# Layer 1 of a two-layer kernel: soft-MoE dispatch weights normalised with slots on partitions, then transposed

**Profiler page.** One profiled execution on the slowest core, in us unless ns is written; L12 is line 12 of the kernel. 1 busy time (PEld: TensorE's weight loads), 2 busy tenths in 40 slices (PEclk: granted clock), 3 DMA queues, 4 the chain that ended last, 5 costly groups with the idle time before them and its releaser, 6 DMA issues. The chain is left out here.

```text
span 695.9 us, 15001 instructions
## 1 busy us (share of the span) xinstructions
PE 629.3 (90%) x4107; PEld 519.6 (75%) x4108; DVE 467.7 (67%) x1550; ACT 367.2 (53%) x819; POOL 268.9 (39%) x542
## 2 busy tenths in 40 slices
PE   4499999999772999999788999999999999999995
PEld 3388889988661999999535677778777777787773
DVE  4799899998524455545346677777787777877642
ACT  3489888898531444444113554544455545454552
POOL 1434667676545211111244343433444434332201
PEclk9699999999895899999999999999999999999999
DMA  5171122111014777776000000000000000000000
GB/s 147 32 244 47 54 65 72 53 53 55 26 44 143 239 237 233 231 238 208 23 15 9 8 17 16 5 11 15 15 15 15 15 15 8 11 13 8 9 8 15
DMA packets 39170, 46.73 MB, mean 67 GB/s; under 512 B 5152, under 2 KB 30816, under 8 KB 39136
## 3 DMA queue, kind: packets, MB, share of 16 engines
q1 hardware_dynamic: 35232, 39.24, 17.7%
q0 software_dynamic: 3328, 6.82, 3.5%
q10 hardware_dynamic: 576, 0.26, 0.1%
HBM read 34.58 MB, written 7.80 MB: 61 GB/s over the span
## 5 line engine op out<-in xcount | busy, mean ns | idle before, releaser
L450 PE MATMUL banks<-xg_cols,w 128*128 128x128 f32 x624 | 78.4, 280 | 0.3 <-ACT xg_cols L484 0.3
L450 PEld LDWEIGHTS banks<-xg_cols,w 128*128 128x128 f32 x624 | 75.0, 197 | 0.6 <-issue 0.6
L477 ACT ACTIVATE gate<-banks,b_cols 128x128 f32<-128x128 f32 x156 | 44.5, 368 | 58.2 <-PE banks L450 58.2
L509 DVE SCALAR_TENSOR_TENSOR hidden<-banks,b_cols,gate 128x128 f32<-128x128 f32 x156 | 44.2, 345 | 44.9 <-ACT gate L477 35.4
L1529 PE MATMUL banks<-ffn_w,act_cols 128*128 128x128 f32 x512 | 66.2, 278 | 0.7 <-ACT act_cols L1680 0.7
L1529 PEld LDWEIGHTS banks<-ffn_w,act_cols 128*128 128x128 f32 x512 | 60.6, 192 | 7.9 <-issue 6.4
L1523 PE MATMUL banks<-slots_cols,ffn_w 128*128 128x512 f32 x128 | 64.1, 606 | 0.8 <-ACT slots_cols L1695 0.8
L535 POOL DMA_DIRECT2D xg<-sorted_x x40 | 21.8, 546 | 80.9 <-PE banks L459 62.6
L1680 ACT ACTIVATE act_cols<-banks 128x512 f32<-128x512 f32 x64 | 38.2, 597 | 28.0 <-PE banks L1523 28.0
L1746 POOL TENSOR_TENSOR rstd_b<-mean_var_b,eps 128x2 f32<-128x2 f32 x16 | 3.1, 195 | 105.5 <-DVE mean_var_b L1815 105.5
L634 PE MATMUL banks<-h_cols,cm_Wk_now 128*128 128x256 f32 x128 | 40.6, 399 | 2.5 <-ACT h_cols L834 1.8
(11 more groups left out here) (246 smaller groups left out, 1591.3 us busy)
## 6 DMA issues: line engine op xcount, KB each, us to landing
w<-w_dram SPq DMA_DIRECT2D x39, 512.0 KB, 4.2
xg<-sorted_x POOLq DMA_DIRECT2D x40, 64.0 KB, 3.8
sorted_y<-y_rows SPq DMA_DIRECT2D x39, 64.0 KB, 3.1
x_in_rows<-x_dram SPq DMA_DIRECT2D x16, 128.0 KB, 2.2
x_res<-x_dram SPq DMA_DIRECT2D x16, 128.0 KB, 2.3
xa<-normed SPq DMA_DIRECT2D x16, 128.0 KB, 2.2
out_dram<-final SPq DMA_DIRECT2D x16, 128.0 KB, 1.8
stage<-normed SPq DMA_DIRECT2D x14, 128.0 KB, 2.1
```

The source lines that it names most:

```text
L450: last = pe.matmul(bank(u, k, c * P, (c + 1) * P), w1[parity][u][:, lo:lo + P], xg_cols[u][:, :], start=True, stop=True)
L477: act.activation(gate[u][:, c, :], bank(u, 2, c * P, (c + 1) * P), ACT.Sigmoid, bias=b1_cols[:, bass.ds(e1 * GC + XC + c, 1)]).then_inc(ga ...
L509: last = dve.scalar_tensor_tensor(hidden[u][:, c, :], bank(u, 1, c * P, (c + 1) * P), b1_cols[:, bass.ds(e1 * GC + c, 1)], gate[u][:, c, : ...
```

**Timings so far.**

- time, median of 3 runs: 699.93 us (698.56 to 700.29)
- the profiled execution: span 695.9 us
- PE busy: 629.3 us, 90% of the span
- DVE (VectorE) busy: 467.7 us, 67%
- ACT (ScalarE) busy: 367.2 us, 53%
- POOL (GpSimd) busy: 268.9 us, 39%
- chain of work that ended last, by engine: PE 38%, DVE 8%, issue 2%, POOL 1%
- stretch 582.4 to 602.0 us, one step of layer 1: 19.60 us: PE 19.42, PEld 15.03, DVE 15.02, ACT 10.11, POOL 7.89 busy; granted clock 1.00

**Computes.**

```python
def _L1_attn_ref(x, ...):                 # linear attention, 16 heads
    q, k, v = split(x @ W_qkv); q = relu(rmsnorm(q)); k = relu(rmsnorm(k))
    kv = einsum('bhnd,bhne->bhde', k, v)
    out = einsum('bhnd,bhde->bhne', q, kv) / (einsum('bhnd,bhd->bhn', q, k.sum(2)) + EPS_DEN)
    return out @ W_out + b_out

def _L1_ffn_ref(x, gamma_x, gamma_slot, slot_embeds, w1, w2):
    xn = rms_norm(x, gamma_x); se = rms_norm(slot_embeds, gamma_slot)
    logits = jnp.einsum('bsd,etd->bset', xn, se)
    dispatch = jax.nn.softmax(logits, axis=1)                      # over the tokens
    slots = jnp.einsum('bsd,bset->betd', xn, dispatch)
    h = jax.nn.gelu(slots @ w1, approximate=False)
    processed = h @ w2
    combine = jax.nn.softmax(logits.reshape(b, s, e * t), axis=-1) # over the slots
    return jnp.einsum('bnd,bsn->bsd', processed.reshape(b, e * t, d), combine)

x = _layernorm(x + _L1_attn_ref(x, ...)); x = _layernorm(x + _L1_ffn_ref(x, ...))
```

**Patch.** The exponential is taken while slots are still on partitions: ScalarE reads the logits from banks 2 and 3, with minus the slot maximum as its bias, and sums each slot's weights as it goes (`slot_exps`, `slot_sums`), in two pairs of chunks, one ahead of the copy of the attention output (`att_cols`) and one behind it. VectorE divides them by their sums (`normalised_shares`), in two halves, the first ahead of part E's sum and statistics, the second behind them. TensorE transposes these shares, ScalarE copies them to `dispatch`, and the product with `xn` as the stationary operand gives the slots directly as columns in bank 4. For the token maximum, VectorE first takes the maximum over the four chunks of slots (`chunk_peak`), TensorE transposes two 128x128 bf16 blocks of it, and VectorE reduces those. In TensorE's stream the mixing product now stands ahead of the token shift and the slot product; the transposes of `slots_n`, the transpose of the slot maximum and the rank-4 product are gone. Buffers, semaphores, two memsets of a column of ones and counts of waits that follow from this are left out below.

```diff
...
@@ -1533,9 +1532,7 @@
                     if f:
                         keep_busy(2)
                         pe.wait_ge(S["xn_ready"][uf], nf * NT + NT)
-                        if b:
-                            pe.wait_ge(S["slots_n_ready"][ub], nb + 1)
-                        turn(banks[:, 4, :], xn, uf, "xn_turned")
+                        turn(banks[:, 5, :], xn, uf, "xn_turned")
@@ -1543,34 +1540,20 @@
                             last = pe.matmul(banks[:, j, 0:3 * D], cols[ua][:, j * P:(j + 1) * P], w_qkv[:, :],
                                              start=True, stop=True)
                         last.then_inc(S["qk_ready"][ua], 1)
-                    if b:
-                        pe.wait_ge(S["slots_n_ready"][ub], nb + 1)
-                        for s in range(SC):
-                            last = pe.transpose(banks[:, 6, s * P:(s + 1) * P], slots_n[ub][:, s, :], ident)
-                        last.then_inc(S["slots_turned"][ub], 1)
                     if f:
                         pe.wait_ge(S["xn_cols_ready"][uf], nf + 1)
                         if b:
                             pe.wait_ge(S["combine_ready"][ub], nb + 1)
                         for s in range(SC):
-
                             last = pe.matmul(by_slot(s), slot_cols[:, s * P:(s + 1) * P], xn_cols[uf][:, :],
                                              start=(s % 2 == 0), stop=False, skip_group_check=True)
-                            if s % 2:
-                                last.then_inc(S["by_slot_ready"][uf], 1)
+                        last.then_inc(S["by_slot_ready"][uf], 1)
                     if b:
                         pe.wait_ge(S["slots_cols_ready"][ub], nb + 1)
                         pe.wait_ge(mix_read, nb * 2 + ub + 1)
-                        hidden_chunks((0, 1))
-                    if f:
-                        keep_busy(1)
-                        pe.wait_ge(S["slot_peak_ready"][uf], nf * 2 + uf + 1)
-                        pe.transpose(peak_turned[0:SC, :], slot_peak[uf][:, :], ident_bf[:, :]
-                                     ).then_inc(S["slot_peak_turned"][uf], 1)
-                    if b:
-                        hidden_chunks((2,))
+                        hidden_chunks((0, 1, 2))
                     if a:
-                        keep_busy(2 if f else 4)
+                        keep_busy(3 if f else 4)
                         pe.wait_ge(S["q_rows_ready"][ua], na * NT + NT)
                         pe.wait_ge(S["k_rows_ready"][ua], na + 1)
                         pe.wait_ge(S["v_rows_ready"][ua], na + 1)
@@ -1591,15 +1574,11 @@
                                              start=True, stop=True)
                         last.then_inc(S["att_ready"][ua], 1)
                     if f:
-                        pe.wait_ge(S["slot_shift_ready"][uf], nf * 2 + uf + 1)
-                        pe.wait_ge(S["slot_logits_ready"][uf], nf * SC + SC)
+                        pe.wait_ge(S["chunk_peak_ready"][uf], nf * 2 + uf + 1)
                         for j in range(NT):
-                            for s in range(SC):
-                                last = pe.matmul(banks[:, 4 + j, s * P:(s + 1) * P],
-                                                 slot_logits[uf][:, s, j * P:(j + 1) * P], ident,
-                                                 is_transpose=True, start=(s == 0), stop=False,
-                                                 skip_group_check=True)
-                        last.then_inc(S["by_token_ready"][uf], 1)
+                            last = pe.transpose(peak_turned[:, j * P:(j + 1) * P],
+                                                chunk_peak[uf][:, j * P:(j + 1) * P], ident_bf[:, :])
+                        last.then_inc(S["chunk_peak_turned"][uf], 1)
@@ -1617,15 +1596,16 @@
                                              att_cols[ua][:, j * P:(j + 1) * P], w_out[:, :],
                                              start=True, stop=True)
                         last.then_inc(S["wout_ready"][ua], 1)
+                    if b:
+                        process((2, 3)).then_inc(S["proc_ready"][ub], 1)
                     if f:
+                        pe.wait_ge(S["shares_ready"][uf], nf * 2 + 2)
                         pe.wait_ge(S["token_peak_ready"][uf], nf + 1)
                         for j in range(NT):
-                            last = pe.matmul(banks[:, 4 + j, :], ones_bf[0:SC, :],
-                                             slot_shift[uf][:, :, :].rearrange("c s p -> c (s p)"),
-                                             start=False, stop=True, skip_group_check=True)
-                        last.then_inc(S["by_token_shifted"][uf], 1)
-                    if b:
-                        process((2, 3)).then_inc(S["proc_ready"][ub], 1)
+                            for s in range(SC):
+                                last = pe.transpose(banks[:, 4 + j, s * P:(s + 1) * P],
+                                                    slot_exps[uf][:, s, j * P:(j + 1) * P], ident)
+                        last.then_inc(S["shares_turned"][uf], 1)
                     ue, ne = at(2)
@@ -1638,19 +1618,6 @@
                             pe.wait_ge(wout_read, SEQ + 1)
                         pe.transpose(token_turned[0:NT, :], token_peak[uf][:, :], ident_bf[:, :]
                                      ).then_inc(S["token_peak_turned"][uf], 1)
-                        pe.wait_ge(S["dispatch_ready"][uf], nf * NT + NT)
-                        for s in range(SC):
-                            dst = banks[:, 4 + s // 2, P + (s % 2) * N129:P + (s % 2 + 1) * N129]
-                            for j in range(NT):
-                                last = pe.matmul(dst, dispatch[uf][:, j, s * P:(s + 1) * P], xn[uf][:, j, :],
-                                                 start=(j == 0), stop=(j == NT - 1))
-                        last.then_inc(S["slots_ready"][uf], 1)
-                        pe.wait_ge(S["token_shift_ready"][uf], nf + 1)
-                        shift = token_shift[uf][:, :, :].rearrange("c j p -> c (j p)")
-                        for s in range(SC):
-                            last = pe.matmul(by_slot(s), ones_bf[0:NT, :], shift,
-                                             start=False, stop=True, skip_group_check=True)
-                        last.then_inc(S["by_slot_shifted"][uf], 1)
@@ -1659,6 +1626,18 @@
                                                  combine[ub][:, s, j * P:(j + 1) * P], processed[ub][:, s, :],
                                                  start=(s == 0), stop=(s == SC - 1))
                         last.then_inc(S["mix_ready"][ub], 1)
+                    if f:
+                        pe.wait_ge(S["token_shift_ready"][uf], nf + 1)
+                        shift = token_shift[uf][:, :, :].rearrange("c j p -> c (j p)")
+                        for s in range(SC):
+                            last = pe.matmul(by_slot(s), ones_bf[0:NT, :], shift,
+                                             start=False, stop=True, skip_group_check=True)
+                        last.then_inc(S["by_slot_shifted"][uf], 1)
+                        pe.wait_ge(S["dispatch_ready"][uf], nf * NT + NT)
+                        for j in range(NT):
+                            last = pe.matmul(banks[:, 4, :], xn[uf][:, j, :], dispatch[uf][:, j, :],
+                                             start=(j == 0), stop=(j == NT - 1))
+                        last.then_inc(S["slots_ready"][uf], 1)
...
@@ -1680,9 +1659,17 @@
                             act.activation(act_cols[ub][:, c, :], banks[:, 6 + c % 2, :], ACT.Gelu
                                            ).then_inc(S["gelu_ready"][ub], 1)
 
+                    def slot_exponentials(chunks):
+                        act.wait_ge(S["slot_peak_ready"][uf], nf * 2 + uf + 1)
+                        act.wait_ge(S["chunk_peak_ready"][uf], nf * 2 + uf + 1)
+                        for s in chunks:
+                            act.activation(slot_exps[uf][:, s, :], by_slot(s), ACT.Exp,
+                                           bias=slot_peak[uf][:, s:s + 1], accum_out=slot_sums[uf][:, s:s + 1]
+                                           ).then_inc(S["slot_exps_ready"][uf], 1)
+
                     if f:
                         act.wait_ge(S["xn_turned"][uf], nf * 2 + uf + 1)
-                        act.activation(xn_cols[uf][:, :], banks[:, 4, 0:T], ACT.Identity, scale=gx_col[:, 0:1]
+                        act.activation(xn_cols[uf][:, :], banks[:, 5, 0:T], ACT.Identity, scale=gx_col[:, 0:1]
                                        ).then_inc(S["xn_cols_ready"][uf], 1)
                     if b:
-                        act.wait_ge(S["slots_turned"][ub], nb + 1)
-                        act.activation(slots_cols[ub][:, :], banks[:, 6, :], ACT.Identity, scale=gx_col[:, 0:1]
-                                       ).then_inc(S["slots_cols_ready"][ub], 1)
                         gelus((0, 1, 2))
```

(84 more changed lines are left out.)

**Effect.** Change in run time: +8.1%.

The kernel became slower: 755.77 us (median of four runs, 752.52 to 759.38) against 699.24 us, a ratio of 1.081 with a 95% interval of 1.079 to 1.084. Ten steps of layer 1 took 236.7 us in the trace after (from the turn of `xn`, TensorE's transpose that opens a step, at 413.15 us to the one at 649.87 us), 23.7 us each, against 19.7 us for the same ten before, 4.0 us more. All fourteen full steps took 331.0 us against 277.1 us, which is 54 of the 60 us between the two traces; the rest lies in the steps at the ends.

A forecast was written before the change was run, and what follows sets the result against it. TensorE bounds layer 1 before the change, busy 19.42 of 19.60 us; new waits add 2.5 to 3.8 us a step less what the chain makes up, say 3.3, so 46 us over fourteen steps plus a little outside: 748 us, range 724 to 764.

The forecast's parts named there:

- The direction: Whole kernel: slower by over 0.3%, chance 0.90; 0.03 within 0.3%, 0.07 faster.
- the main cause: Second half of the step: VectorE waits in order for ScalarE's exponentials, delaying `processed`; TensorE idles, about 3.3 us a step.
- the chain: Behind the last GELU: table load 1.28 us, exponentials 1.3 us, reciprocal and multiply about 1.0 us; part E's sum 2.9 us late.
- The first half of the step: No gain expected: TensorE still waits there for the scaled keys, which VectorE delivers as late as before.
- The two exponentials: ScalarE behind the table load: about 0.47 us each and 0.19 us for each sum, 1.3 us together.
- The order on TensorE: Token shift and slot product, formerly filling time ahead of the mixing product, now stand behind it; TensorE idles waiting for `processed`.
- The rival: ScalarE and VectorE slip the waits into slack; TensorE stays the bound, keeping 1.2 us a step: 682 us; chance faster 0.07.

**Why the prediction was right, and where it was not.**

The kernel was forecast to go from 699.9 to 748 us, in a range of 724 to 764 us; it took 755.8 us. The direction and the main cause were right; the waiting was sized too long, and the lower clock of TensorE behind it was not in the sum.

**The main cause: VectorE stands still for the new exponentials with other work behind it.** The forecast was that VectorE, which runs in order, would wait for a table load and two exponentials on ScalarE before it could do the first half of the shares, and that everything behind it on VectorE would come late: the sum and statistics of another sequence (part E) and `processed`, the copy of the slot MLP's output that the mixing product on TensorE waits for. The trace shows the wait, 1.07 us in a step, with the reciprocal and product of 0.8 us behind it, and part E's sum starting 1.88 us later in the step than before. With the first half of the shares moved behind part E's statistics and nothing else changed, the kernel took 706.7 us (1.010 times the time before, interval 1.008 to 1.012), so 49 of the 56 us hang on that place in VectorE's stream. With Identity in place of Exp there, which takes the table load out of the chain (and leaves no softmax), part E's sum started 1.15 us sooner, a step with the clock up was about 1.0 us shorter and the kernel took 729.5 us.

**What the forecast had not seen: TensorE's clock.** It let TensorE idle in the second half of the step and priced that at the length of the wait. In fact, TensorE did only transposes and waited for half of a stretch of 3.5 us, and behind it the granted clock stood near the half level, 1.2 GHz; the mixing product took up to 3.8 us instead of 2.05 us in 12 of 16 groups. The Trainium skill, page "TensorE: Matmul & The Clock Gate", section "HAM oscillation — how this bites in real kernels", says that a wait which comes back in every iteration can throttle the clock in every iteration, so that the cost is paid each time; the trace agrees for 12 of 16 mixing products, with 0.53 granted in the one measured closely, though the waits in the page's example are for a DMA and longer than any wait here. With unread products put into the waits the mixing product took 2.05 us again and the kernel 733.5 us: adding work gave back 22 us. In the fourteen full steps of the traces, 277.1 us became 331.0 us with the change and 306.0 us with the unread products: of the 54 us lost there, 29 are the longer path at full clock and 25 the clock. Moving the shares gives back most of the first and all of the second: with VectorE in time, the mixing product took 2.05 us in every step.

**The chain was sized too long.** Part E's sum was forecast 2.9 us late and came 1.9 us late. Three things were missed. The first half of the step became 0.44 us shorter, so the last GELU and all behind it start sooner; the forecast said no gain there, since VectorE would deliver the scaled keys as late as before, but it had them 0.2 us sooner. The two exponentials took 1.0 us and not 1.3 us, because the second starts 0.46 us behind the first, while the sum of the first is still being read. And from the reciprocal to part E's sum 0.8 us passed, not 1.0 to 1.1. The Trainium skill, page "ScalarE: Activation LUTs", section "What ACT_TABLE_LOAD costs", gives 1283 ns for the load and about 1380 ns for a drain with it; the trace agrees on the load, 1283 ns, and shows no drain here, as the first exponential starts 1.30 us after the load does. The forecast used the trace's load alone, and that was right.

**The two errors largely cancelled.** The forecast said 3.3 us more a step, all of it waiting. Measured were 4.0 us in ten steps on end: about 2.1 us of longer path (a step of 21.76 us where the clock stayed up, against 19.7) and about 1.9 us of slow clock. That the time came within 8 us of the forecast was in good part luck: only half of the loss was foreseen.

**The order on TensorE costs only where VectorE is late.** The forecast also laid the loss to the mixing product standing ahead of the slot product. Putting it behind again, alone, gave 718.9 us: the slot product then fills the wait, and the mixing product took 2.05 us. But with VectorE in time the order is worth nothing that shows: both moves together took 707.1 us (ratio 1.011), the shares' move alone 706.7 us (ratio 1.010). So the late VectorE costs 12 us with the old order, the new order costs nothing with VectorE in time, and both together cost 49 us: 37 of them come only where the two meet, and of these four kernels only that one has slow mixing products.

**The rival, that TensorE would keep the work saved, was wrong.** Even with both moves undone the kernel is about 1% slower than before. The rival counted on 1.2 us less work in a step. In the fourteen full steps TensorE was busy for 274.1 of 277.1 us before and for 265.0 of 282.9 us with the shares moved: 0.7 us of work are saved in a step, and 1.1 us of new waiting, for `processed` or for the copies to `dispatch`, take their place.

**What to carry to other kernels.**

In an engine that runs in order, ask of each new instruction not how long it takes but how long it waits and what stands behind it: a consumer of a fresh result goes behind all that is ready already. When a change makes the matrix engine wait in every step, price the work behind the wait at the lower clock as well, and look at the granted clock there before explaining the time. If unread products put into such a wait make the kernel faster, the clock is part of the loss. Undo each part of a change alone and then both: two parts that cost little apart can cost much together.

**What the runs showed of the hardware.**

The clock fell without one long wait: in the step whose mixing product begins at 595.18 us and took 3.69 us, the longest single wait of TensorE in the second half was 1.34 us, with transposes of 1.06, 0.44 and 0.22 us between that wait and others of 0.61 and 0.42 us. It did not fall in every step: at 549.90 us the mixing product took 2.05 us after a wait of 1.32 us for `processed`, about the same as in the steps where it took 3.1 to 3.8 us (1.34 to 1.66 us). With the first half of the shares moved on VectorE, TensorE went from the slot MLP to the transposes without a wait in the step read closely, and waited 0.6 to 1.3 us for `processed` in the fourteen full steps, and the mixing product took 2.05 us in all of them. What exactly makes the clock fall, the runs do not show.

Two activations with a sum, 128x256 fp32 each from PSUM, started 0.46 us apart, although the first took 0.47 us and the read of its sum another 0.19 us: the read runs beside the next activation.
